# Cross attention on eight cores: keys through Wq and values through Wout by pairs of heads in float32

## What was changed

The masked keys and values are laid out by head, row and batch, so that the 32 columns of one pair of heads lie together. The products for g are turned round: the masked keys of a pair are the stationary operand (32 columns, one column group for each pair), Wq without its padding is the moving one (320 columns), and six products do what 24 did. The result is copied to SBUF and turned by four transposes before ScalarE places it as g. The values go through Wout in the same way, in plain float32 and without their split. One mask operation on VectorE serves three chunks. The orders of loads and of all engines are rewritten. Core of the diff:

```diff
@@ -87,10 +87,9 @@
     m.wqT = sb("wqT", [128, NX, PAIRS * 128])
     m.caT = sb("caT", [CR, NC, ROWS])
     m.kv2 = sb("kv2", [2 * ROWS, H])
-    m.k2blk = sb("k2blk", [128, NX, B * HT])
-    m.v2blk = sb("v2blk", [128, NX, B * HT])
-    m.v2_h = sb("v2_h", [128, NX, B * HT], f32r)
-    m.v2_l = sb("v2_l", [128, NX - 1, B * HT], f32r)
+    m.k2blk = sb("k2blk", [128, NX, HEADS, T, B])
+    m.v2blk = sb("v2blk", [128, NX, HEADS, T, B])
+    m.gT = sb("gT", [128, HEADS, SLOT])
     m.g = sb("g", [128, B, PAIRS, 2, SUMS])
     m.vw_h = sb("vw_h", [128, H], f32r)
     m.vw_l = sb("vw_l", [128, H], f32r)
...
+            sp.dma_start(m.mask[:, 0:NX - 1, :].rearrange("p j h -> p (j h)"),
+                         const[:, HEAD_MASK:HEAD_MASK + (NX - 1) * HEADS]).then_inc(s.mask_loaded, 16)
             sp.dma_start(m.xT[:, 1, :, :], xT[1]).then_inc(s.xT_loaded[1], 16)
             sp.dma_start(m.xT[:, 2, :, :], xT[2]).then_inc(s.xT_loaded[2], 16)
+            sp.dma_start(m.wk[:, :, :], wk).then_inc(s.wk_loaded, 16)
             sp.dma_start(m.cT[:, 0, :, :], cT[0]).then_inc(s.cT_loaded[0], 16)
-            sp.dma_start(m.wk[:, :, :], wk).then_inc(s.wk_loaded, 16)
             sp.wait_ge(s.ca_zeroed, 1)
             sp.dma_start(m.caT[:, :, 0:BT], caT).then_inc(s.ca_loaded, 16)
-            sp.dma_start(m.wkca[:], wkca).then_inc(s.ca_loaded, 16)
             sp.dma_start(m.wv[:, :, :], wv).then_inc(s.wv_loaded, 16)
             sp.dma_start(m.wvca[:], wvca).then_inc(s.wvca_loaded, 16)
-            at = HEAD_MASK + (NX - 1) * HEADS
-            sp.dma_start(m.last_mask[SLOT:128, :], const[0:SLOT, at:at + HEADS]).then_inc(s.last_mask_loaded, 16)
+            sp.dma_start(m.wkca[:], wkca).then_inc(s.ca_loaded, 16)
+            sp.dma_start(m.wqT[:, 0:NX - 1, :], wqT[:, 0:NX - 1, :]).then_inc(s.wqT_loaded, 16)
+            sp.dma_start(m.mask[SLOT:128, NX - 1, :], const[0:SLOT, HEAD_MASK + (NX - 1) * HEADS:HEAD_MASK + NX * HEADS]
+                         ).then_inc(s.mask_loaded, 16)
+            sp.dma_start(m.cT[:, 1, :, :], cT[1]).then_inc(s.cT_loaded[1], 16)
+            sp.dma_start(m.wqT[SLOT:128, NX - 1, :], wqT[0:SLOT, NX - 1, :]).then_inc(s.wqT_loaded, 16)
+            sp.dma_start(m.xT[:, 3, :, :], xT[3]).then_inc(s.xT_loaded[3], 16)
+            sp.dma_start(m.wout[:, :, :], wout).then_inc(s.wout_loaded, 16)
+            sp.dma_start(m.bias[:, :], bias).then_inc(s.bias_loaded, 16)
+            sp.dma_start(m.x[:, 3, :, :], x[3]).then_inc(s.x_loaded[3], 16)
             sp.dma_start(m.x[:, 0, :, :], x[0]).then_inc(s.x_loaded[0], 16)
-            sp.dma_start(m.wqT[:, 0:NX - 1, :], wqT[:, 0:NX - 1, :]).then_inc(s.wqT_loaded, 16)
-            sp.dma_start(m.wqT[SLOT:128, NX - 1, :], wqT[0:SLOT, NX - 1, :]).then_inc(s.wqT_loaded, 16)
-            sp.dma_start(m.wout[:, :, :], wout).then_inc(s.wout_loaded, 16)
-            sp.dma_start(m.cT[:, 1, :, :], cT[1]).then_inc(s.cT_loaded[1], 16)
-            sp.dma_start(m.bias[:, :], bias).then_inc(s.bias_loaded, 16)
+            sp.dma_start(m.x[:, 2, :, :], x[2]).then_inc(s.x_loaded[2], 16)
             sp.dma_start(m.x[:, 1, :, :], x[1]).then_inc(s.x_loaded[1], 16)
-            sp.dma_start(m.x[:, 2, :, :], x[2]).then_inc(s.x_loaded[2], 16)
-            sp.dma_start(m.xT[:, 3, :, :], xT[3]).then_inc(s.xT_loaded[3], 16)
-            sp.dma_start(m.x[:, 3, :, :], x[3]).then_inc(s.x_loaded[3], 16)
...
@@ -494,35 +490,41 @@
                                 ).then_inc(s.p_split, 1)
                 pool.wait_ge(s.p_split, 2 * b + u + 1)
 
-            g.memset(m.g[:, :, :, :, :], 0.0).then_inc(s.g_zeroed, 1)
-            pool.wait_ge(s.g_zeroed, 1)
-            g.memset(m.wout_l[0:SLOT, NX - 1, :].bitcast(f32), 0.0).then_inc(s.wout_zeroed, 1)
-            pool.wait_ge(s.wout_zeroed, 1)
+            def zero_g():
+                g.memset(m.g[:, :, :, :, :], 0.0).then_inc(s.g_zeroed, 1)
+                pool.wait_ge(s.g_zeroed, 1)
+
+            def zero_low_wout():
+                g.memset(m.wout_l[0:SLOT, NX - 1, :].bitcast(f32), 0.0).then_inc(s.wout_zeroed, 1)
+                pool.wait_ge(s.wout_zeroed, 1)
+
             split_second_x()
+            zero_g()
             split_context(0)
+            split_last_x()
+            zero_low_wout()
+            split_context(1)
             place_sums()
             value_residue(0)
-            split_context(1)
             low_values(0)
+            value_residue(1)
             split_probs_A(0, 0)
             split_probs_A(0, 1)
-            value_residue(1)
+            add_bias(0)
+            add_bias(1)
+            add_bias(2)
             low_values(1)
-            add_bias(0)
             split_probs_A(1, 0)
+            value_residue(2)
             split_probs_A(1, 1)
-            split_last_x()
-            value_residue(2)
+            split_probs_A(2, 0)
             low_values(2)
-            add_bias(1)
-            split_probs_A(2, 0)
             split_probs_A(2, 1)
             value_residue(3)
+            split_probs_A(3, 0)
             low_values(3)
-            add_bias(2)
+            split_probs_A(3, 1)
             add_bias(3)
-            split_probs_A(3, 0)
-            split_probs_A(3, 1)
 
         @block.tensor
...
                     at = H + 2 * j * ROWS
-                    last = nc.tensor.transpose(m.a_bank[:, at:at + 2 * ROWS], whole_chunk(m.kv2[:, :], j),
-                                               m.ident[0:2 * ROWS, 0:2 * ROWS])
+                    by_token = m.a_bank[:, at:at + 2 * ROWS].rearrange("p (y t b) -> p y b t", t=T, b=B)
+                    last = nc.tensor.transpose(by_token, whole_chunk(m.kv2[:, :], j), m.ident[0:2 * ROWS, 0:2 * ROWS])
                 last.then_inc(s.kv2_turned, 1)
 
+            def pairs_of_heads(dst, blk, rhs):
+
+                for ch, j in ((0, 0), (1, 0), (2, 1), (3, 1), (1, 1), (3, 2)):
+                    rows = slice(SLOT if j == NX - 1 else 0, 128)
+                    first = (ch, j) in ((0, 0), (1, 0), (2, 1), (3, 1))
+                    final = (ch, j) in ((0, 0), (2, 1), (1, 1), (3, 2))
+                    last = mm(dst[ROWS * ch:ROWS * (ch + 1), 0:H],
+                              blk[rows, j, 2 * ch:2 * ch + 2, :, :].rearrange("p h t b -> p (h t b)"), rhs(rows, j),
+                              start=first, stop=final)
+                return last
+
             def keys_behind_wq():
+
                 pe.wait_ge(s.wqT_loaded, 32)
-                pe.wait_ge(s.wqT_zeroed, 1)
                 pe.wait_ge(s.c_filled, 1)
-                pe.wait_ge(s.kv2_masked, NX)
+                pe.wait_ge(s.kv2_masked, 1)
+                pairs_of_heads(m.b_bank, m.k2blk,
+                               lambda rows, j: by_head(m.wqT[rows, j, :])[:, :, 0:D]).then_inc(s.gT_made, 1)
+
+            def turn_keys_behind_wq():
+
+                pe.wait_ge(s.gT_copied, 1)
+                pe.wait_ge(s.gT_zeroed, 1)
                 for ch in range(PAIRS):
-                    for j in range(NX):
-                        last = mm(m.b_bank[:, ch * 128:(ch + 1) * 128], m.wqT[:, j, ch * 128:(ch + 1) * 128],
-                                  m.k2blk[:, j, :], start=(j == 0), stop=(j == NX - 1))
-                last.then_inc(s.g_made, 1)
+                    last = nc.tensor.transpose(m.b_bank[:, ch * 128:(ch + 1) * 128],
+                                               m.gT[:, 2 * ch:2 * ch + 2, :].rearrange("p j d -> p (j d)"),
+                                               m.ident[:, :])
+                last.then_inc(s.g_turned, 1)
 
             def values_through_wout():
-                pe.wait_ge(s.v2_split, 2)
-                pe.wait_ge(s.wout_split, 2)
-                pe.wait_ge(s.wout_zeroed, 1)
-                split_chain(m.a_bank[:, 0:H], lambda k: m.v2_h[:, k, :], lambda k: m.v2_l[:, k, :],
-                            m.wout_h, m.wout_l, NX, range(NX)).then_inc(s.vw_made, 1)
+
+                pe.wait_ge(s.kv2_masked, 2)
+                pe.wait_ge(s.wout_loaded, 16)
+                pairs_of_heads(m.a_bank, m.v2blk, lambda rows, j: m.wout[rows, j, :]).then_inc(s.vw_made, 1)
...
             keep_warm(WARM_BEFORE_TRANSPOSES)
-            pe.wait_ge(s.ident_made, 1)
+            project_queries(1, range(NX))
             transpose_queries(0)
-            project_queries(1, range(NX))
+            project_queries(2, range(NX))
             scores_B(0)
-            project_queries(2, range(NX))
             project_keys(0, 0, m.t_bank[0])
             project_keys(0, 1, m.t_bank[1])
             last_rows()
+            scores_A(0)
             transpose_maxima(0)
+            turn_last_rows()
             project_values(0)
-            turn_last_rows()
             shifted_scores_B(0)
-            scores_A(0)
             keys_behind_wq()
+            transpose_queries(1)
             transpose_scores_A(0, 0)
-            transpose_queries(1)
+            turn_keys_behind_wq()
+            values_through_wout()
+            scores_B(1)
```

(251 more changed lines are left out.)

6 lines of the change are left out of this document (1 added, 5 removed).

## What the kernel has to compute

```python
query = x @ Wq
hs = mha(query, enc @ Wk, enc @ Wv)            # A: 124 context rows
ca_q1 = einsum('btc,th->bch', ca, Wq_ca)       # ca: the last 4 rows
ca_q1 = ca_q1[:, linspace(0, 191, 128), :]
ca_hs1 = mha(ca_q1, x, x)                      # B
ca_q2 = ca_hs1 @ Wq
ca_hs2 = mha(ca_q2, ca @ Wk_ca, ca @ Wv_ca)    # C: 4 keys and values
out = (hs + ca_hs2) @ Wout + b_out + x
```

## Baseline

| | |
|---|---|
| time, median of 3 runs | 70.69 us (70.67 to 70.78) |
| span of the profiled execution, slowest core | 69.3 us |
| PE busy | 61.6 us (89%) |
| DVE busy | 53.0 us (76%) |
| ACT busy | 41.4 us (60%) |
| POOL busy | 30.4 us (44%) |
| chain that ended last | PE 61%, DVE 17%, issue 8%, DMA 8% |

### One profiled run, no edit

How to read it: one execution, slowest core, us unless ns; L and a number is a source line. 1 busy time by engine, 2 the same in 40 slices (tenths; PEclk the granted TensorE clock), 3 DMA queues, 4 the chain that set the end, 5 groups by cost and what they waited for, 6 DMA issues and landing times.

```text
span 69.3 us, 1773 instructions; the slowest of 8 cores (67.5 to 69.3 us)
## 1 busy us (share of the span) xinstructions
PE 61.6 (89%) x634; PEld 51.3 (74%) x634; DVE 53.0 (76%) x141; ACT 41.4 (60%) x97; POOL 30.4 (44%) x51
## 2 busy tenths in 40 slices
PE   4996699969999997599999999999899999899740
PEld 3752468769769995499989899997788788697520
DVE  3051686899769999756799967977979999999850
ACT  5250518394969959884765870757989189541400
POOL 5996081630001380687710079524563749940000
PEclk9999857999999999999999999999999999999999
DMA  0888988999999200002236002000000000030013
GB/s 0 238 101 210 196 278 244 228 269 309 288 343 324 102 0 0 0 9 95 95 93 185 10 0 98 3 3 0 5 0 9 0 0 0 0 104 0 0 70 119
DMA packets 4640, 6.98 MB, mean 101 GB/s; under 512 B 936, under 2 KB 3048, under 8 KB 4632
## 3 DMA queue, kind: packets, MB, share of 16 engines
q1 hardware_dynamic: 4632, 6.87, 34.8%
HBM read 5.89 MB, written 0.98 MB: 99 GB/s over the span
## 4 chain that ended last, share of the span: by engine, by line
PE 61%; DVE 17%; issue 8%; DMA 8%; SPq 1%; ACT 1%
DMA wq<-in_wq 8%; PE b_bank L701 5%; PE s_bank L731 4%; PE b_bank L649 4%; PE s_bank L533 4%; PE b_bank L709 4%; PE t_bank L740 4%; PE a_bank L757 3%; PE r L619 3%; PE r L539 2%; PE r L540 2%; PE a_bank L630 2%; DVE s L1258 2%; PE s_bank L665 2%; DVE y L1295 1%
## 5 line engine op out<-in xcount | busy, mean ns | idle before, releaser
L493 POOL TENSOR_TENSOR p_lo<-pA,p_hi 124x512 f16<-124x512 f32 x8 | 9.3, 1161 | 8.4 <-ACT p_hi L958 6.7
L533 PE MATMUL s_bank<-warm 128*128 128x256 bf16 x35 | 7.4, 389 | 1.0 <-DVE warm L1106 1.0
L473 POOL TENSOR_TENSOR v_res<-v_nat,v_hi 124x320 f32<-124x320 f32 x4 | 3.1, 769 | 8.7 <-ACT v_nat L894 8.5
L533 PEld LDWEIGHTS s_bank<-warm 128*128 128x128 bf16 x35 | 4.5, 141 | 3.0 <-DVE warm L1106 1.0
L950 ACT ACTIVATE pB<-t_bank 128x512 f32<-128x512 f32 x8 | 4.5, 589 | 2.7 <-PE t_bank L687 2.7
L479 POOL TENSOR_TENSOR v_lo<-v_res,v_mid 124x320 bf16<-124x320 f32 x4 | 3.1, 770 | 6.4 <-ACT v_mid L894 6.4
L1187 DVE TENSOR_REDUCE maxB<-s_bank 128x4 f32<-128x512 f32 x8 | 5.3, 684 | 0.7 <-PE s_bank L665 0.5
L1187 DVE TENSOR_REDUCE maxA<-s_bank 128x4 f32<-128x496 f32 x8 | 5.2, 667 | 0.3 <-PE s_bank L731 0.3
L1220 DVE TENSOR_TENSOR shift<-s_bank,maxA 128x496 f32<-128x496 f32 x8 | 5.2, 669 | 0.1
L955 ACT ACTIVATE pA<-t_bank 124x512 f32<-124x512 f32 x8 | 4.8, 598 | 0.4 <-PE t_bank L740 0.3
L740 PE MATMUL t_bank<-ident,shift 128*124 128x128 f32 x32 | 5.0, 279 | 0.0
(11 more groups left out here) (206 smaller groups left out, 207.0 us busy)
## 6 DMA issues: line engine op xcount, KB each, us to landing
x<-in_x SPq DMA_DIRECT2D x4, 256.0 KB, 8.6
xT<-in_xT SPq DMA_DIRECT2D x4, 192.0 KB, 4.6
out<-y SPq DMA_DIRECT2D x4, 160.0 KB, 1.8
cT<-in_cT SPq DMA_DIRECT2D x2, 256.0 KB, 7.1
wqT<-in_wqT SPq DMA_DIRECT2D x1, 512.0 KB, 7.1
wout<-in_wout SPq DMA_DIRECT2D x1, 480.0 KB, 9.0
vw<-vw_parts SPq DMA_DIRECT2D x3, 160.0 KB, 3.0
wq<-in_wq SPq DMA_DIRECT2D x2, 176.0 KB, 4.2
```

What stands on the lines that cost most here:

```text
L473: g.tensor_tensor(by_head(m.v_res[0:SE, :]), by_head(m.v_nat[0:SE, :]), m.v_hi[0:SE, b % 2, :, 0:D], ALU.subtract).then_inc(s.v_res_made, 1)
L493: g.tensor_tensor(m.p_lo[0:SE, u, :, :], m.pA[0:SE, u, :, :], m.p_hi[0:SE, u, :, :], ALU.subtract).then_inc(s.p_split, 1)
L533: mm(m.s_bank[0][:, 0:WARM_COLS], m.warm[:, :], m.warm[:, 0:1].to_broadcast([128, WARM_COLS]), start=True, stop=True)
```

## Timing with the edit

The edit cost 1.3% of the run time.

The changed kernel took 71.38 us (70.77 to 71.62, 4 runs) against 70.68 us of the kernel before: ratio 1.0134, 95% interval 1.0085 to 1.0184. Measured again on another chip it took 71.76 us against 70.60 us, ratio 1.0077, 1.0018 to 1.0136.

The account below looks back on a forecast made before the run. TensorE was taken to bound the kernel between 20 and 31 us, if VectorE could follow. Sparing 2.6 us plus 0.4 minus 0.9 of waiting gave 2.1 us gained: 68.6 us, between 67.3 and 70.4.

Parts of the forecast that it names:

- the gain of the new products: Keys through Wq and values through Wout as six products each, with four new transposes: TensorE spared 2.6 us.
- the sum: Whole path: 2.6 us spared on TensorE plus 0.4 us from the front minus 0.9 us of waiting, 2.1 us gained.
- Six products in two rounds of 0.30 us: Keys through Wq, values through Wout: six float32 products on four column groups, about 0.6 us instead of 2.88 and 1.37 us.
- four groups overlap: In the new products: four column groups run at once as two do, so six products are two rounds, about 0.6 us.
- VectorE 1.6 us less: VectorE loses the low part of the values and masks, gains one copy of about 0.45 us: 1.6 us less work.
- The longer chain to g: Mask, product, copy, transposes and placing by ScalarE before the probabilities on x: 0.9 us of waiting.
- The front order: Second queries ahead of the first transposes, third x split sooner: 0.4 us gained of TensorE's 0.56 us wait.
- The slower way: Groups don't overlap, TensorE saves only 0.2 us, longer chain and load order cost 1 us: 71.5 us; slower had chance 0.13.
- The later orders: The rewritten orders after the front of the kernel: counted as nothing.

## Afterwards

### Why the prediction was wrong

The prediction was 68.6 us, between 67.3 and 70.4; the kernel takes 71.4 us, against 70.7 us before. Two things failed: the gain of the new products is not there, and the clock takes time that the sum did not hold.

The main cause of the slower time is that the rewritten front order leaves TensorE idle at two places, between about 9 and 16 us into the run, and that its clock then falls to half on some cores. With the new products in the old order neither of these two waits was longer than 0.4 us on any core of the profiled execution. With warming products in both of the idle places, and nothing else changed, the kernel took 70.62 us instead of 71.76 us on the same chip, and 0 of 80 cores lost clock instead of 23. A core that loses it ends 1.6 us later (medians 69.2 against 67.6 us), and the slowest of eight cores sets the time, so a loss on one core in four is paid in nearly every run.

Point by point:

- *Six products in two rounds of 0.30 us, 0.6 us each time: wrong.* This is the failed term of the sum, and it was wrong in the price of a round and in their number. The price rested on reading a row with x8 as eight products. A product in float32 leaves two records, so the 1.20 us of the last rows were four products, 0.60 us for a pair on two column groups. (For the same reason the 24 products for g that the six replace were twelve.) The hope that four groups overlap came true: the first four of the six took 0.57 us together. But the fifth and sixth ran one behind the other, 0.63 and 0.65 us, so there were three rounds and 1.85 us. TensorE was spared 0.1 us and not 2.6 us; with that the sum is 0.1 + 0.4 - 0.9 = -0.4 us, a small loss.
- *VectorE 1.6 us less: about right.* Its busy time fell by 2.0 us (53.2 to 51.3 us, the medians of the eight cores).
- *The longer chain to g, 0.9 us of waiting: wrong in the changed kernel, right in kind.* With the new products alone, in the old order, TensorE waited 1.5 us for g on every core, against 0.2 to 0.7 us before, and the kernel took 72.21 us, 1.9% more than before. The new order puts other work in that place, and the wait is gone.
- *The front order, a gain of 0.4 us: wrong in sign.* The second queries ahead of the first transposes wait for the second x, 0.8 to 2.4 us on the eight cores of the profiled execution, where before the first transposes stood in between and that wait was 0.4 us at most. The first scores of B wait, in the two profiled executions, up to 1.7 and 2.6 us for keys that VectorE stacks behind work that hangs on the first context. The prediction counted no cost of the clock at all, though the row of granted clock on the page of before had a dip of the same kind (0.50 from 8 to 10 us on its core 2, behind a wait of 1.1 us for a piece of Wq).
- *The slower way, 71.5 us: near in number by luck.* It had the groups without the hoped overlap, six products of 0.3 us, 1.8 us. They did overlap; the 1.85 us came about as three rounds at twice the price. The further 1 us, from the longer chain and late loads of x, came from the clock instead.
- *The later orders, counted as nothing: too low.* Cores that kept their clock end at 67.6 us against 68.0 us before on the same chip, in spite of the later front. In the two profiled executions the stretch from the first to the last product of the probabilities on x is 28.9 us on core 2 (26.9 to 55.8 us) against 31.1 us before (26.6 to 57.7 us). Not all of that is a gain: the values through Wout (1.37 us before) and the second scores of B (0.39 us) now stand ahead of this stretch. What each of the later moves brings was not tried. Going by the slowest core of each run among those that kept their clock (median 68.15 against 68.8 us), the change would be worth about 0.65 us: an estimate, and rather a high one, since it compares the slowest of fewer cores with the slowest of eight. The one run in which no core lost its clock took 70.22 us against 70.60 us before. With the first idle place filled by fewer products and the second made shorter by an earlier stacking of the keys, the two runs in which no core lost clock took 69.38 and 69.94 us.

What stays open: why a core loses the clock behind one wait and keeps it behind another of the same length or longer. On one core a wait of 2.6 us passed without a loss, on others 1.79 and 1.83 us did not, nor did 0.91 us on a core of the kernel with the new products alone. Open is also why the sixth product did not run beside the fifth, which is on another column group.

### What to carry to other kernels

Count the records of a product before taking its price from a row: a group of x8 can be four products. On several cores read the granted clock of each one, and ask of a new order where TensorE will stand still and for how long, since one core that loses its clock sets the time of all. Filling such a place with idle products can be worth more than the time they take.

### What the runs showed of the hardware

Four products in float32 of 320 columns, each on a column group of 32, ran at the same time: 0.57 us for the four, where one alone took 0.63 us and two on two groups 0.60 us. The Trainium skill ("TensorEngine Tiling (Array Packing)", Theoretical Speedup) states up to 4 times for a dimension of 32; the four products agree. The mean over a whole row hides it: the six products lie unevenly on the groups (1, 2, 1 and 2), the last two ran alone, and 1.85 us for 12 records is 0.154 us a record, as much as the 0.150 us of the last rows on two groups.

The clock fell on single cores and not on a die, mostly on others from one execution to the next of the same program. Ahead of the fall TensorE had been idle for 1.79 to 2.38 us in the profiled executions of the changed kernel, 1.10 us in that of the kernel before, 0.91 us with the new products alone, and 1.8 to 4.0 us with the front orders of TensorE and ScalarE put back. In the changed kernel the fall came about a microsecond after work had begun again (core 7: work from 11.59 us, steps of 0.29 us from 12.8 us, until 16.2 us, each taking nearly twice its time). With the front orders put back, on three cores behind waits of 2.3 to 3.2 us, it was there when work began. How often the clock falls differs with the chip as well: the kernel before lost it on 1 of 152 cores on one chip, and on another on 8 of 144, without one execution in which the four cores of one die ran at 0.85 to 0.86.
